# First products of two stages placed among the last turns of the stage in front, with one dispatch tile computed ahead

## The diff under test

In the context stage, the first product (tile 0, all three parts) stands in turn T+1, behind the last probabilities' transposes and in front of the last attended tile's turning. In self-attention the three parts of tile 0's product stand in turns T, T+1 and T+2, each in front of `turn_attended`. ScalarE writes the high parts of Wo one turn earlier. GpSimd splits the first chunk of Wo in turn T-2 and the other three right behind its last shift, ahead of the low parts of tiles 3 to 5. The norms and projection stages then start at tile 1. In the norms stage the dispatch softmax of tile 0 is computed, and the routing stage starts it at tile 1. In the routing stage `turn_combine` of a tile comes one turn later, behind `slot_inputs` of the same tile; the last turn but one has two of them.

```diff
 # context stage, TensorE
+                if t == T + 1:
+                    pe.wait_ge(a_hi_ready, 1)
+                    products(... A_hi[0], M2_hi ...); products(... A_hi[0], M2_lo ...)
+                    pe.wait_ge(a_lo_ready, 1)
+                    products(... A_lo[:, c, 0:P], M2_hi ..., last=True).then_inc(x1_done, 1)
                 if t >= 2:
                     turn_attended(t - 2)
 # projections, TensorE
-            for t in range(T + 1):
+            for t in range(1, T + 1):
 # self-attention, GpSimd
-                if t >= 4:
+                if 4 <= t < T - 1:
                     low_attended(t - 4)
-            for c in range(NC):
-                ... Wo_lo[:, c, :] ...
-                if c < 2:
-                    low_attended(T - 4 + c)
+                if t == T - 2:
+                    low_weights(0)
+            for c in range(1, NC):
+                low_weights(c)
+            for t in range(3, T - 2):
+                low_attended(t)
 # self-attention, TensorE
+                if t == T:
+                    pe.wait_ge(sc_ready, 4 * T)
+                    pe.wait_ge(a_hi_ready, 1)
+                    products(... A_hi[0], Wo_hi ..., chunk_ready=wo_hi_ready)
+                if t == T + 1:
+                    products(... A_hi[0], Wo_lo ..., chunk_ready=wo_lo_ready)
+                if t == T + 2:
+                    pe.wait_ge(a_lo_ready, 1)
+                    products(... A_lo[:, c, 0:P], Wo_hi ..., last=True).then_inc(x2_done, 1)
                 if t >= 3:
                     turn_attended(t - 3)
 # self-attention, ScalarE
-                if T - 1 <= t < T + 1:
+                if T - 2 <= t < T:
                     ... two chunks of Wo_hi ...
 # norms, TensorE
-            for t in range(T + 4):
+            for t in range(1, T + 4):
                 ...
+                if t == T + 2:
+                    transposes(pe, bank[0], LG[:, 0, :], 2).then_inc(l_turned, 1)
 # norms, ScalarE, at the end
+            act.activation(le[0][:, :, :], le[0][:, :, :], ACT.Exp).then_inc(de_ready, 1)
 # norms, VectorE: maximum and subtraction in turn T+3; sum, reciprocal, product at the end
 # routing, TensorE
-                    if t < T:
+                    if 1 <= t < T:
                         turn_logits(t)
                     ...
                         slot_inputs(t - 2)
-                    if 1 <= t <= T:
+                    if 2 <= t <= T:
+                        turn_combine(t - 2)
+                    if t == T:
                         turn_combine(t - 1)
```

More of the change, by code:

```diff
@@ L143, in build @@
             M2_lo, A_lo = over("M2_lo", [P, NC, D], "M2"), over("xA_lo", [P, NC, TOK], "AT")
-            ahead = tuple(sem(name) for name in ("m2_hi_ready", "m2_lo_ready", "xa_hi_ready", "xa_lo_ready"))
+            ahead = tuple(sem(name) for name in ("m2_hi_ready", "m2_lo_ready", "xa_hi_ready", "xa_lo_ready", "x1_done"))
             MU = nc.alloc_sbuf_tensor_at("MU", [P, NC, ES], F32, offset=AHEAD)
@@ L156, in build @@
             mu_ready = sem("mu_ready")
-            split = tuple(sem(name) for name in ("wo_hi_ready", "wo_lo_ready", "fa_hi_ready", "fa_lo_ready"))
+            split = tuple(sem(name) for name in ("wo_hi_ready", "wo_lo_ready", "fa_hi_ready", "fa_lo_ready", "x2_done"))
             a01 = ExitStack()
@@ L232, in build @@
                 cmax = sde("cmax", [P, T])
+                le = [over(f"le{u}", [P, 4, S], "M2", 2 + u, F32) for u in range(2)]
+                dmax = [sde(f"dmax{u}", [P, 4]) for u in range(2)]
+                dsum = [sde(f"dsum{u}", [P, 4]) for u in range(2)]
+                drec = [sde(f"drec{u}", [P, 4]) for u in range(2)]
+                dispatch = tuple(sem(name) for name in ("l_turned", "dmax_ready", "dsub_ready", "de_ready", "dsum_ready",
+                                                        "drec_ready", "disp_ready"))
                 with ExitStack() as st:
                     phase_norms(nc, a, *begin_phase(), buffers(st), over, bank, X, ones, transposes,
-                                AT, Wo_hi, Wo_lo, fA_hi, fA_lo, split, XN, LG, cmax, MU, mu_ready, WR, w1_loaded)
+                                AT, Wo_hi, Wo_lo, fA_hi, fA_lo, split, XN, LG, cmax, MU, mu_ready, WR, w1_loaded,
+                                le, dmax, dsum, drec, dispatch)
                 with ExitStack() as st:
                     phase_routing_and_experts(nc, a, *begin_phase(), buffers(st), over, bank, X, ident, transposes,
-                                              XN, LG, cmax, AT, M2, WR, w1_loaded, stored, out)
+                                              XN, LG, cmax, AT, M2, WR, w1_loaded, stored, out,
+                                              le, dmax, dsum, drec, dispatch)
 def phase_queries(nc, a, sem, retire, sb, over, bank, X, ident, ones, eps, ident_ready, transposes,
@@ L606, in phase_context @@
     SLOT = [None, None, None, 0, 1, 2, 3, 0]
-    m2_hi_ready, m2_lo_ready, a_hi_ready, a_lo_ready = ahead
+    m2_hi_ready, m2_lo_ready, a_hi_ready, a_lo_ready, x1_done = ahead
     mask_bias = [sb(f"mask_bias{u}", [P, KEYS]) for u in range(2)]
@@ L749, in _ @@
                     scores(t, (2, 3)).then_inc(scores_done, 1)
+                if t == T + 1:
+                    pe.wait_ge(a_hi_ready, 1)
+                    products(pe, bank[0][:, :], lambda c: A_hi[0][:, c, :], lambda c: M2_hi[:, c, :], first=True,
+                             chunk_ready=m2_hi_ready)
+                    products(pe, bank[0][:, :], lambda c: A_hi[0][:, c, :], lambda c: M2_lo[:, c, :],
+                             chunk_ready=m2_lo_ready)
+                    pe.wait_ge(a_lo_ready, 1)
+                    products(pe, bank[0][:, :], lambda c: A_lo[:, c, 0:P], lambda c: M2_hi[:, c, :], last=True
+                             ).then_inc(x1_done, 1)
                 if t >= 2:
@@ L868, in phase_projections @@
     ones_ready = sem("v2_ones_ready")
-    x1_done = sem("x1_done")
     x1_ready = sem("x1_ready")
@@ L1017, in _ @@
                     transposes(pe, bank[7], reln, NC).then_inc(rel_turned, 1)
-                if t:
-                    turn(t - 1)
+                turn(t - 1)
             def heads(k, m):
@@ L1289, in phase_attention @@
     NREL = len(c2p)
-    wo_hi_ready, wo_lo_ready, a_hi_ready, a_lo_ready = split
+    wo_hi_ready, wo_lo_ready, a_hi_ready, a_lo_ready, x2_done = split
     with nc.Block() as block:
@@ L1302, in _, with low_weights @@
         def _(pool):
+            def low_weights(c):
+                pool.wait_ge(wo_hi_ready, c + 1)
+                pool.tensor_tensor(Wo_lo[:, c, :], Wo[:, c, :], Wo_hi[:, c, :].bitcast(F32), ALU.subtract
+                                   ).then_inc(wo_lo_ready, 1)
             def low_attended(t):
@@ L1315, in _ @@
                                        ALU.subtract).then_inc(shifted, 1)
-                if t >= 4:
+                if 4 <= t < T - 1:
                     low_attended(t - 4)
-            for c in range(NC):
-                pool.wait_ge(wo_hi_ready, c + 1)
-                pool.tensor_tensor(Wo_lo[:, c, :], Wo[:, c, :], Wo_hi[:, c, :].bitcast(F32), ALU.subtract
-                                   ).then_inc(wo_lo_ready, 1)
-                if c < 2:
-                    low_attended(T - 4 + c)
+                if t == T - 2:
[4 more added lines that the diff above has]
+                low_attended(t)
             retire(pool)
@@ L1389, in _ @@
                     scores(t)
+                if t == T:
+                    pe.wait_ge(sc_ready, 4 * T)
+                    pe.wait_ge(a_hi_ready, 1)
+                    products(pe, bank[0][:, :], lambda c: A_hi[0][:, c, :], lambda c: Wo_hi[:, c, :], first=True,
+                             chunk_ready=wo_hi_ready)
+                if t == T + 1:
+                    products(pe, bank[0][:, :], lambda c: A_hi[0][:, c, :], lambda c: Wo_lo[:, c, :],
+                             chunk_ready=wo_lo_ready)
+                if t == T + 2:
+                    pe.wait_ge(a_lo_ready, 1)
+                    products(pe, bank[0][:, :], lambda c: A_lo[:, c, 0:P], lambda c: Wo_hi[:, c, :], last=True
+                             ).then_inc(x2_done, 1)
                 if t >= 3:
@@ L1457, in _ @@
                     act.activation(A_hi[v][:, :, :], AT[:, :, v * P:(v + 1) * P], ACT.Copy).then_inc(a_hi_ready, 1)
-                if T - 1 <= t < T + 1:
+                if T - 2 <= t < T:
                     act.wait_ge(wo_loaded, 16)
-                    for c in range(2 * (t - T + 1), 2 * (t - T + 1) + 2):
+                    for c in ((0, 1), (2, 3))[t - T + 2]:
                         act.activation(Wo_hi[:, c, :], Wo[:, c, :], ACT.Copy).then_inc(wo_hi_ready, 1)
 def phase_norms(nc, a, sem, retire, sb, over, bank, X, ones, transposes,
-                AT, Wo_hi, Wo_lo, A_hi, A_lo, split, XN, LG, cmax, MU, mu_ready, W1, w1_loaded):
+                AT, Wo_hi, Wo_lo, A_hi, A_lo, split, XN, LG, cmax, MU, mu_ready, W1, w1_loaded,
```

(45 more changed lines are left out.)

## What the kernel has to compute

```python
# x: (16, 64, 512); ctx: (16, 512, 512)
x = x + xattn(layernorm(x), ctx, mask)      # scores, softmax, attended @ (Wv' Wfc') + bias
x = x + attn(layernorm(x))                  # 16 heads, relative positions c2p and p2c, then ctx @ Wo + bo
x = x + ffn(layernorm(x))                   # soft mixture of experts, 16 experts, 16 slots each

# ffn:
xn = layernorm(x)                           # gamma, beta
logits = einsum('bnd,des->bnes', l2norm(xn) * scale, l2norm(mu))
dispatch = softmax(logits, axis=1)          # over the 64 tokens
combine = softmax(logits.reshape(B, N, E * S), axis=-1)
slot_in = einsum('bnd,bnes->besd', xn, dispatch)
h = gelu(slot_in @ w1 + b1); slot_out = h @ w2 + b2
out = einsum('besd,bnes->bnd', slot_out, combine)
```

## Where the time went without the edit

| what | value |
|---|---|
| time, median of 3 runs | 507.47 us (503.93 to 508.15) |
| time of the profiled execution | 507.38 us, its span 505.6 us |
| PE (TensorE) busy | 457.2 us, 90% of the span |
| DVE (VectorE), ACT (ScalarE), POOL (GpSimd) busy | 259.0, 186.5, 181.2 us |
| mean granted clock of TensorE | 0.966 |
| PE idle ahead of the turning of the last attended context tile | 0.91 us, for DVE |
| PE idle in the last three turns of self-attention | 1.43 us and 1.12 us for DVE, 0.64 us between |
| PE idle from the last turn of self-attention to the norms stage | 1.09 us |
| DVE per turn of the routing stage, steady | 3.9 us from one tile to the next |

### Profiler output for the unedited kernel

The page is one execution under the profiler, slowest core; times in us unless marked ns, Lnnn a source line. Parts: engine busy times, 40 slices in busy tenths (PEclk is TensorE's granted clock), DMA queues, the critical chain, the costliest instruction groups (busy, mean ns, idle before and its releaser), DMA issues. The chain is left out here.

```text
span 505.6 us, 9352 instructions
## 1 busy us (share of the span) xinstructions
PE 457.2 (90%) x3736; PEld 321.2 (64%) x3736; DVE 259.0 (51%) x560; ACT 186.5 (37%) x375; POOL 181.2 (36%) x158
## 2 busy tenths in 40 slices
PE   5999988999989899999989597879985888999997
PEld 4786854433337697877768486768864667864444
DVE  3986133323335855432456794616775781025555
ACT  5342133323234524222221353642353665234332
POOL 4007043224112638000610244573663440017772
PEclk9999999999998999999999997859998999999999
DMA  8990071889946010045496697011604104200111
GB/s 302 318 419 22 0 286 48 333 358 425 375 171 189 0 43 1 0 110 149 137 344 191 155 241 184 4 44 42 292 1 131 38 0 173 79 0 22 44 41 64
DMA packets 23228, 72.99 MB, mean 144 GB/s; under 512 B 2320, under 2 KB 3856, under 8 KB 19728
## 3 DMA queue, kind: packets, MB, share of 16 engines
q1 hardware_dynamic: 23184, 72.38, 41.8%
HBM read 60.84 MB, written 11.53 MB: 143 GB/s over the span
## 5 line engine op out<-in xcount | busy, mean ns | idle before, releaser
L1846 POOL TENSOR_TENSOR so_lo<-so,so_hi 128x512 fp32r<-128x512 f32 x28 | 35.2, 1288 | 45.8 <-ACT so_hi L1924 45.8
L1937 DVE TENSOR_TENSOR so<-bank,M 128x512 f32<-128x512 f32 x32 | 22.1, 692 | 38.7 <-PE bank L1881 35.4
L1313 POOL TENSOR_TENSOR sc<-sc,hsmax 128x512 f32<-128x512 f32 x16 | 16.7, 1043 | 51.8 <-DVE hsmax L1411 51.8
L1924 ACT ACTIVATE so_hi<-so 128x512 fp32r<-128x512 f32 x32 | 20.2, 632 | 30.1 <-DVE so L1937 25.5
L674 POOL TENSOR_SCALAR mask_bias<-mask 128x512 f32<-128x512 uint8 x8 | 11.9, 1490 | 52.8 <-DVE sm L771 38.2
L729 PE MATMUL bank<-ctx,probT 128*64 128x512 f32 x128 | 29.2, 598 | 0.0
L1869 PE MATMUL bank<-SI,WR 128*128 128x256 f32 x128 | 27.9, 380 | 1.4 <-PEq L1682 1.4
L1869 PEld LDWEIGHTS bank<-SI,WR 128*128 128x128 f32 x128 | 24.2, 190 | 5.0 <-issue 1.8
L1172 DVE COPY qp<-bank 128x288 f32<-128x288 f32 x32 | 13.2, 456 | 21.4 <-PE bank L1055 18.4
L1246 ACT ACTIVATE qp<-bank 128x288 f32<-128x288 f32 x32 | 12.1, 437 | 31.6 <-PE bank L1055 28.0
L1403 DVE TENSOR_TENSOR sc<-bank,c2p 128x256 f32<-128x256 f32 x32 | 17.4, 583 | 11.8 <-PE bank L1341 11.8
(11 more groups left out here) (256 smaller groups left out, 1138.0 us busy)
## 6 DMA issues: line engine op xcount, KB each, us to landing
ctx<-in_ctx SPq DMA_DIRECT2D x16, 1024.0 KB, 8.6
ctxTw<-in_ctxT SPq DMA_DIRECT2D x6, 1024.0 KB, 10.1
scr_c2p<-qp SPq DMA_DIRECT2D x8, 576.0 KB, 4.0
scr_p2c<-qp SPq DMA_DIRECT2D x8, 576.0 KB, 6.6
ctxT<-in_ctxT SPq DMA_DIRECT2D x4, 1024.0 KB, 9.9
c2p<-scr_c2p SPq DMA_DIRECT2D x8, 512.0 KB, 4.5
p2c<-scr_p2c SPq DMA_DIRECT2D x16, 256.0 KB, 5.3
WR<-in_w SPq DMA_DIRECT2D x1, 4096.0 KB, 13.6
```

The costliest lines, as they stand in the source:

```text
L1313: pool.tensor_tensor(pairs, pairs, smax[t % 2][:, 8 * k:8 * k + 8].unsqueeze(2).broadcast_to([P, 8, S]), ALU.subtract).then_inc(shifted, 1)
L1846: eng.tensor_tensor(so_lo[n % NSO][:, :], so[n % NSO][:, :], so_hi[n % NSO][:, :].bitcast(F32), ALU.subtract).then_inc(ready, 1)
L1924: act.activation(so_hi[n % NSO][:, :], so[n % NSO][:, :], ACT.Copy).then_inc(so_hi_ready, 1)
L1937: dve.tensor_tensor(so[n % NSO][:, :], bank[g][:, :], b2x[:, g, :], ALU.add).then_inc(so_ready, 1)
```

## On the chip

The edit saved 0.73% of the run time.

The changed kernel takes 501.65 us (median of 18 executions, 498.55 to 506.3); the kernel before took 505.62 us in the same comparison (18 executions, 501.97 to 511.75). The ratio is 0.9927 with a 95% interval of 0.9901 to 0.9953: about 3.7 us shorter (2.4 to 5.0). It leaves out the slowest executions, over 1.5% above the fastest of their kernel, so it isn't the ratio of the two medians. The profiled execution took 501.74 us, with a span of 499.9 us at a mean granted clock of 0.979; that of the kernel before had 505.6 us at 0.966.

A forecast was written before the change was run, and what follows sets the result against it. TensorE was taken to bound the kernel where the change acts, 90% busy, losing time at stage borders. 2.5 + 6 - 0.5, about 8 us of 507.5, gave 499.5 us, 495.5 to 503.5 in 8 of 10 cases.

The forecast's parts named there:

- the self-attention border: End of self-attention into norms: 2.79 us of products fill 3.2 us of idle time and TensorE keeps its clock; about 6 us gained.
- 5.05, nearly 1 and 0.5 us: Self-attention into norms: first product leaves norms (5.05), last attend shortens (nearly 1), ScalarE has no weights to copy (0.5).
- The context border: Context stage into projections: the 4.42 us first product moves, takes 2.79 us and covers a 0.91 us wait; about 2.5 us gained.
- the 1.09 us border: Between context stage and projections: this border alone was taken not to lower the clock for tile 1.
- the routing part: Norms end and routing stage: about nothing, -1.5 to +1 us, as VectorE sets the pace between; entered as -0.5 in the sum.
- the 2.71 us wait for the first dispatch tile: Routing stage: this wait of 2.71 us was to go.
- the tail: Routing stage, in front of the last slot inputs: last two combine tiles wait for one bank, about 2 us lost.

## Afterwards

### Why the prediction was right on the direction and too large

The forecast was 499.5 us (495.5 to 503.5), about 8 us less than before, with a chance of 0.77 for over 1% faster. Measured are 501.65 us, inside the range, and a gain of 0.73%, 3.7 us; the outcome that was given a chance of 0.19, a change within 1%, came about.

**Main cause of the gain: the self-attention border.** The forecast was that the three parts of tile 0's product would fill idle times of TensorE in the last turns of self-attention and keep its clock up, worth 6 us. The mechanism was right. From the transposes of tile 6's probabilities to tile 1's product in the norms stage it takes 11.0 us instead of 18.4 or, in a second profile of the same kernel, 16.3; the granted clock from 328 to 336 us is 1.00 instead of 0.57. With this part of the change alone the kernel took 500.2 us (ratio 0.9915, 0.9885 to 0.9945), about 4.3 us less than before. When the norms stage did the product again, so that the inserted ones were mere filler, the kernel still took 501.95 us (ratio 0.9946, 0.9913 to 0.9978): more work for TensorE, and faster, since the 12 matmuls that follow the border take 2.87 us instead of 5.05 or 4.43. These two runs also moved the splitting of Wo one turn earlier; that alone was not run.

**The starting point was one execution.** The profile that the sum rests on took 507.38 us at a mean clock of 0.966, longer than 27 of 35 executions of the kernel before, whose median was 504.93 us; the forecast took its gain off 507.5 us. TensorE's last turns of self-attention fell to the low clock in three of four profiles of kernels with that border as before, and kept full clock in the fourth; that is 2.1 us of the border's 7.35. The forecast's 6 us lie between the 7.35 and 5.2 us that the two profiles give, so the border itself was not mis-sized; its terms as written (5.05, nearly 1 and 0.5 us) add up to nearly 6.5 rather than 6. The Trainium skill says in "TensorE: Matmul & The Clock Gate", section "What's actually happening", that one kernel shows different numbers of slow matmuls from run to run; the profiles here agree, with 1.93 us and 1.14 us for the last attend in the two profiles of the kernel before, and 2.87 us in one profile and 4.4 us in four others for the first product of the projections, where these five kernels have the same code.

**The context border.** Forecast: 2.5 us, and no fall of the clock from the 1.09 us border alone. From the last attend of the context stage to tile 1's product it is 2.56 us shorter in all three profiles that have the change, and tile 1 ran at full clock each time. But with the product left where it was and at full clock, which happened once in five profiles, the same stretch is 1.54 us shorter by luck alone, so against that case the change is worth 1.0 us. With this part alone the kernel took 504.25 us (ratio 0.9983, 0.9949 to 1.0017): 0.9 us less, which is not clear of nothing. Why less than 2.56 us show in the times is only partly explained by this.

**The step that failed: the routing part.** It was summed as a loss of 0.5 us (between a loss of 1.5 and a gain of 1) and costs 1.4 us in the profile; alone it made the kernel slower, 507.57 us, ratio 1.0043 (1.0009 to 1.0078), 2.2 us. The forecast said that the 2.71 us wait for the first dispatch tile goes. It did not: 2.31 us of it now stand ahead of the dispatch of tile 1. The slot inputs still come 2.1 us earlier from the second tile on (8.55 us into the stage instead of 10.64), but the norms stage in front is 1.0 us longer (1.2 was forecast), and the tail costs 2.5 us, not 2: a wait of 1.86 us for the one bank of the combine weights, and the 0.6 us of transposes of one more tile. With only the combine order put back, the routing stage is 1.67 us shorter in the profile (35.42 instead of 37.09 us), which puts the cost on the two combine tiles in one turn; the time of that kernel, 500.52 us (ratio 0.9923, 0.9895 to 0.9952, against 0.9927 for the whole change), neither confirms nor refutes it.

**A term left out: the norms stage itself.** The forecast moved the whole stage forward by what the border gave. With the self-attention border alone changed, the stage is 1.1 us longer from tile 1's product to the routing stage (42.9 us instead of 41.8). In the whole change 0.71 us of this is a wait of TensorE for the first normed tile. VectorE began tile 0 at once but then stood idle for 2.69 us for parameters whose loads begin with the stage. When the product of tile 0 was done in the stage again, the wait was not there (41.8 us).

**The sum, again.** Timed alone, the self-attention border gave 4.3 us (2.8 to 5.8) where 6 were forecast, 1.1 us of the difference in the norms stage; the context border gave 0.9 us (a loss of 0.9 to a gain of 2.6) where 2.5 were forecast; the routing part lost 2.2 us (0.5 to 3.9) where 0.5 were forecast. That adds up to a gain of 3.0 us, near the 3.7 us (2.4 to 5.0) of the whole change, so all three terms came out worse than forecast, though no single part's interval excludes its forecast but that of the self-attention border, and that barely. The profiles alone would give more: over the stretches in which TensorE's work was edited (both borders, the norms stage and the routing stage), the changed kernel is 7.5 us shorter than the first profile of the kernel before, and 5.1 us shorter than the second. The rest stays open. The stretch of self-attention ahead of these, up to the transposes of tile 6's probabilities, took 40.9 to 46.3 us over eight profiles, 43.5 us in the changed kernel. Its granted clock was 0.84 to 0.85 in three of the four kernels that have the new self-attention border and 0.92 in the fourth, against 0.87 to 0.92 in the four that don't. A part of the weights' splitting on ScalarE and GpSimd falls in it now; whether that lowers the clock, or chance, the runs don't show.

### What to carry to other kernels

Useful work of the next stage, put in the idle turns at the end of the one in front, can pay twice: for the idle time it fills, and for the clock that TensorE keeps over the border. At the self-attention border here even useless matmuls paid, so look at the granted clock at each border before counting busy time. What is moved ahead has a partner behind it: check that the next stage's loads have landed when its engines start earlier, and don't let two tiles that share one bank fall in one turn. And before a sum is built on slow stretches of a profile, compare that execution's time and clock with the others of the same kernel.

### What the runs showed of the hardware

- Executions of one kernel differ, in part with the clock. Over 35 of the kernel before, a mean clock of 0.960 to 0.966 came with 506.45 to 511.26 us, one of 0.983 to 0.986 with 502.98 to 504.94 us. It is not the clock alone: the fastest, 501.79 us, had 0.973.
- In the scores of tile 6 of self-attention TensorE stands idle at the same matmul in all eight profiles, behind the 44th of 64, for 1.50 to 4.15 us, and waits for no other engine's work. The traces point to its own instructions: this place and the shorter idle time ahead of it, in the scores of tile 5 (0.69 to 1.79 us), are exactly 256 of TensorE's matmuls and weight loads apart. In all eight profiles the long one ends 2.3 to 2.5 us after a transfer of 16384 bytes starts on the queue that the profile calls instruction, however long the idle time is. In the 4.5 to 7 us ahead of that the core's DMA engines are busy with data for a share of 0.78 to 1.06. No run varied these loads or the instructions, so this is read from the traces and not tried.
